# A fused adaLN block: GpSimd out of the opening, ScalarE in the query split, and waits chunk by chunk

**Profile.** One profiled execution on the slowest core, in us unless ns is written; L12 is line 12 of the kernel. 1 busy time (PEld: TensorE's weight loads), 2 busy tenths in 40 slices (PEclk: granted clock), 3 DMA queues, 4 the chain that ended last, 5 costly groups with the idle time before them and its releaser, 6 DMA issues.

```text
span 1181.4 us, 16695 instructions
## 1 busy us (share of the span) xinstructions
PE 1133.4 (96%) x6710; PEld 528.9 (45%) x6710; DVE 707.0 (60%) x1033; ACT 435.3 (37%) x727; POOL 367.1 (31%) x335
## 2 busy tenths in 40 slices
PE   4799999998999989999999999999999999999998
PEld 1344444453444444444444444444444444444443
DVE  4787988775778668896767979867532211111111
ACT  4567788785626342332421424324142200000000
POOL 3100100002106363564723717446242211111111
PEclk9999999999899999999999999999999999999999
DMA  6940231123011732223212212121121334445441
GB/s 222 335 122 35 86 108 71 38 72 107 10 63 72 248 118 88 72 72 108 76 49 82 101 69 94 65 107 43 72 81 52 140 112 167 167 167 177 173 158 65
DMA packets 52237, 125.94 MB, mean 107 GB/s; under 512 B 5216, under 2 KB 15456, under 8 KB 47040
## 3 DMA queue, kind: packets, MB, share of 16 engines
q1 hardware_dynamic: 52160, 124.87, 30.3%
HBM read 77.15 MB, written 47.71 MB: 106 GB/s over the span
## 4 chain that ended last, share of the span: by engine, by line
PE 82%; DVE 6%; issue 4%; ACT 3%; POOL 2%; DMA 2%; SPq 0%; POOLq 0%; ACTq 0%; DVEq 0%
PE bank L1211 25%; PE bank L1212 25%; PE bank L1213 25%; PE bank L1219 2%; DVE look_buf L970 2%; PE bank L1363 1%; PE bank L1405 1%; DVE w_ffn L970 1%; DMA w_ffn<-in_wmod 1%; DMA xg<-in_x 1%; PE bank L1281 1%; PE bank L1345 1%; DVE shared L989 0%; ACT shared L653 0%; ACT h L621 0%
## 5 line engine op out<-in xcount | busy, mean ns | idle before, releaser
L1211 PE MATMUL bank<-h,w_ffn 128*128 128x512 f16 (+1 forms) x528 | 200.4, 379 | 3.8 <-ACT qp L654 2.2
L577 POOL TENSOR_TENSOR shared<-hid_f,shared 128x512 f16<-128x512 f32 (+1 forms) x88 | 114.0, 1295 | 279.3 <-ACT shared L768 279.3
L1213 PE MATMUL bank<-h,w_ffn 128*128 128x512 f16 (+1 forms) x528 | 200.1, 379 | 0.0
L1212 PE MATMUL bank<-h,w_ffn 128*128 128x512 f16 (+1 forms) x528 | 200.1, 379 | 0.0
L768 ACT ACTIVATE shared<-hid_f 128x512 f16<-128x512 f32 (+1 forms) x88 | 55.6, 632 | 255.4 <-DVE hid_f L1136 250.7
L1143 DVE SCALAR_TENSOR_TENSOR shared<-bank,sc,gb_row 128x512 f32<-128x512 f32 x32 | 24.0, 750 | 205.2 <-PE bank L1213 205.2
L1136 DVE SCALAR_TENSOR_TENSOR hid_f<-bank,sc,shared 128x512 f32<-128x512 f32 (+1 forms) x88 | 65.7, 747 | 126.0 <-issue 82.8
L1211 PE MATMUL bank<-w_ffn 128*128 128x512 f16 x320 | 121.3, 379 | 0.0
L1213 PE MATMUL bank<-w_ffn 128*128 128x512 f16 x320 | 121.2, 379 | 0.0
L1212 PE MATMUL bank<-w_ffn 128*128 128x512 f16 x320 | 121.2, 379 | 0.0
L1211 PE MATMUL bank<-arena,h 128*128 128x512 f16 x256 | 98.7, 385 | 7.1 <-DVE arena L832 2.8
(11 more groups left out here) (222 smaller groups left out, 1946.0 us busy)
## 6 DMA issues: line engine op xcount, KB each, us to landing
hid_dram<-shared SPq DMA_DIRECT2D x80, 256.0 KB, 2.0
w_ffn<-hid_dram SPq DMA_DIRECT2D x8, 2560.0 KB, 9.6
xg<-in_x SPq DMA_DIRECT2D x16, 1024.0 KB, 7.0
qp_dram<-qp SPq DMA_DIRECT2D x8, 1024.0 KB, 4.9
x_dram<-xg SPq DMA_DIRECT2D x8, 1024.0 KB, 4.0
xg<-x_dram SPq DMA_DIRECT2D x8, 1024.0 KB, 4.8
out<-xg SPq DMA_DIRECT2D x7, 1024.0 KB, 11.7
qp<-qp_dram SPq DMA_DIRECT2D x6, 1024.0 KB, 5.2
```

Source lines behind the costliest of these rows:

```text
L577: pool.tensor_tensor(hid[0:m, e % HIDS, 1], hid_f[0:m, e % 2], hid[0:m, e % HIDS, 0], ALU.subtract).then_inc(hid_done, 1)
L1211: pe.matmul(dst, a_hi, b_hi, start=first, stop=False)
L1212: pe.matmul(dst, a_hi, b_lo, start=False, stop=False)
L1213: last = pe.matmul(dst, a_lo, b_hi, start=False, stop=end)
```

**Starting point.**

| what | value |
|---|---|
| median of 3 runs | 1183.91 us (1183.85 to 1184.39) |
| the profiled execution | 1183.39 us, its span 1181.4 us |
| TensorE busy | 1133.4 us (96%) |
| VectorE busy | 707.0 us (60%) |
| ScalarE busy | 435.3 us (37%) |
| GpSimd busy | 367.1 us (31%) |
| TensorE busy in 0 to 30 us of the span | 13.53 us |
| TensorE busy in 30 to 40, in 40 to 50 us | 6.11 us, 7.10 us |
| TensorE busy in 50 to 60, 60 to 70, 70 to 80 us | 10.00, 10.00, 9.42 us |
| VectorE busy in 30 to 40, in 40 to 50 us | 9.23 us, 9.30 us |

**Task.**

```python
mod = (silu(c) @ wmod)                 # 2 batches x 6 rows of 512: sa, ca, ga, sb, cb, gb
h = layernorm(x) * (1 + ca) + sa       # x is 2 x 2048 x 512, fp32
q, k, v = h @ q_w.T + q_b, h @ k_w.T + k_b, h @ v_w.T + v_b   # 16 heads of 32
qp, kp = elu(q) + 1, elu(k) + 1
kv = einsum("bhsd,bhse->bhde", kp, v)  # linear attention
z = einsum("bhsd,bhd->bhs", qp, kp.sum(axis=2))
x = x + clamp(ga) * ((qp @ kv / (z + 1e-6)) @ o_w.T + o_b)
h = layernorm(x) * (1 + cb) + sb
gate, up = h @ lut[gate_idx].T, h @ lut[up_idx].T             # 1376 columns, 16-entry table
x = x + clamp(gb) * ((silu(gate) * up) @ lut[down_idx].T)
```

**Modification.** The modulation rows are made in four column tiles instead of two (two chunks of the contraction in tiles of their own, summed by the matmul that turns the rows), and their largest value is taken after the turn. VectorE takes the lows of group 0's h from GpSimd and places them between the parts of the weight splits; ScalarE orders the highs ahead of the fp32 forms and makes the high of the query weight. The key's bias row has three levels on other rows, with one pair of instructions less, and stands behind the query's scale. The sums of group 1's x stand ahead of stage A on ScalarE, its load ahead of the first indices, and an early Exp loads its table. The first product of every group in both stages waits for h chunk by chunk, and GpSimd adds the output bias to x (xob) two steps later in group 6.

```diff
 C_SPLIT, C_INV_K, C_INV_V, C_INV_Q, C_NEG_Q, C_INV_G, C_HID, C_INV_D, C_INV_O, C_TMP = 16, 17, 18, 19, 20, 21, 22, 23, 24, 26
-SC_ALL = 28
+C_SPLIT_W, C_LOADED = 28, 31
+SC_ALL = 32
...
         modm = sb("modm", [P, 4, KC, BATCHES], F32)
+        mod_pick = sb("mod_pick", [P, 2, BATCHES], F32)
...
         look, wide_done, gu_ready, unpacked, down_ready = sems("look wide_done gu_ready unpacked down_ready")
+        picks_done, q_scaled, q_high = sems("picks_done q_scaled q_high")
...
             sp.dma_start(raw[2], chunked(qwT)).then_inc(raw_in[2], 16)
+            sp.dma_start(xg[:, 1], xv[1]).then_inc(x_in[1], 16)
             load_two(0)
-            sp.dma_start(xg[:, 1], xv[1]).then_inc(x_in[1], 16)
...
             link(pool.memset(kb_ones, 0.0))
-            for i in range(3):
+            for i in (0, 2, 3):
...
             norm_a(0)
-            def h_lo_a(n, par, c):
-                pool.wait_ge(h_f_done, 4 * n + c + 5)
-                pool.tensor_tensor(h[:, par, 1, c], h_f[:, c % 2], h[:, par, 0, c], ALU.subtract).then_inc(h_done, 1)
...
-            for c in range(KC):
-                h_lo_a(0, 0, c)
...
-            stage_a(6, 0, True, {2: [lambda: xob(0, 0)], 6: [lambda: qn_lo(0, 0), lambda: qn_lo(0, 1)],
+            stage_a(6, 0, True, {4: [lambda: xob(0, 0)], 6: [lambda: qn_lo(0, 0), lambda: qn_lo(0, 1)],
...
                         k_acts(g, o // 2)
-                    if more and o == SUM_SLOT:
+                    if more and g and o == SUM_SLOT:
...
             act.wait_ge(h1_ready, 1)
-            for c in range(KC):
-                h_a(0, 0, c)
+
+            def h_part(c, full):
+
+                if not full:
+                    act.wait_ge(xT_done, c + 1)
+                elif c >= 2:
+                    act.wait_ge(h_done, 4 + c - 1)
+                ins = act.activation(h_f[:, c % 2] if full else h[:, 0, 0, c], bank[c % 2][:], ACT.Identity,
+                                     bias=modm[:, 1, c, 0:1], scale=modm[:, 0, c, 0:1])
+                if full:
+                    ins.then_inc(h_f_done, 1)
+
+            for c, full in ((0, False), (0, True), (1, False), (1, True), (2, False), (3, False), (2, True), (3, True)):
+                h_part(c, full)
             w_bound(2, S_Q)
+            act.activation(c1(C_LOADED), head_sum[:, 0:1], ACT.Exp)
+            x_sums(1, 1)
+            act.wait_ge(q_scaled, 1)
+            act.activation(flat(whi[:, 2]), flat(raw[2]), ACT.Copy, scale=c1(C_SPLIT_W + 2)).then_inc(q_high, 1)
...
-            def weight(i, n, count, col):
-
+            def weight_scale(i, n, count, col):
...
                 pow2(n)
-                link(dve.tensor_scalar(c1(C_SPLIT), c1(C_INV + n), 2.0 ** 13, None, ALU.mult))
-                link(dve.tensor_scalar(flat(whi[:, i]), flat(raw[i]), c1(C_SPLIT), None, ALU.mult))
-                dve.scalar_tensor_tensor(flat(wlo[:, i]), flat(raw[i]), c1(C_SPLIT), flat(whi[:, i]),
-                                         ALU.mult, ALU.subtract).then_inc(w_split, 1)
+                link(dve.tensor_scalar(c1(C_SPLIT_W + i), c1(C_INV + n), 2.0 ** 13, None, ALU.mult))
...
+
+            def weight_high(i):
+                link(dve.tensor_scalar(flat(whi[:, i]), flat(raw[i]), c1(C_SPLIT_W + i), None, ALU.mult))
+
+            def weight_low(i):
+                dve.scalar_tensor_tensor(flat(wlo[:, i]), flat(raw[i]), c1(C_SPLIT_W + i), flat(whi[:, i]),
+                                         ALU.mult, ALU.subtract).then_inc(w_split, 1)
...
-            def mod_rows(i, n):
-
-                rows = 2 * HEAD
+            def mod_rows(i):
                 dve.wait_ge(mrows_done, i + 1)
-                dve.tensor_scalar(mod_row[i][0:rows], bank[MROW_BANK[i]][0:rows], head_sum[0:rows, H_AT:H_AT + 1], None, ALU.add).then_inc(mrow_done, 1)
-                dve.wait_ge(mrow_done, i + 1)
-                dve.tensor_reduce(c1(C_MAX + n)[0:rows], mod_row[i][0:rows], AX.X, ALU.max, apply_absolute_value=True).then_inc(mod_maxed, 1)
-
-            def mod_scale(i, n, count):
-                rows = 2 * HEAD
+                dve.tensor_scalar(mod_row[i], bank[MROW_BANK[i]][:], head_sum[:, H_AT:H_AT + 1], None, ALU.add).then_inc(mrow_done, 1)
+
+            def mod_scale(i, n, count, between=None):
                 cols = bank[MCOL_BANK[i]]
+                dve.wait_ge(mcols_done, i + 1)
+                dve.tensor_reduce(c1(C_MAX + n), cols[:, 0:2 * BATCHES * KC], AX.X, ALU.max, apply_absolute_value=True).then_inc(mod_maxed, 1)
+                if between:
+                    between()
                 dve.wait_ge(mod_reduced, count)
-                link(dve.tensor_reduce(c1(C_AMAX + n), cols[:, KC * rows:(KC + 1) * rows], AX.X, ALU.max))
+                link(dve.tensor_reduce(c1(C_AMAX + n), cols[:, P:2 * P], AX.X, ALU.max))
...
                 link(dve.tensor_scalar(c1(C_SPLIT), c1(C_INV + n), 2.0 ** 8, None, ALU.mult))
-                dve.wait_ge(mcols_done, i + 1)
-                src = cols[:, 0:KC * rows].rearrange("p (k s b r) -> p s k b r", k=KC, s=2, b=BATCHES)
+                src = cols[:, 0:2 * BATCHES * KC].rearrange("p (k s b) -> p s k b", k=KC, s=2)
                 for w in range(2):
-                    link(dve.tensor_scalar(modm[:, 2 * i + w], src[:, w, :, :, 0], c1(C_SPLIT), None, ALU.mult))
+                    link(dve.tensor_scalar(modm[:, 2 * i + w], src[:, w], c1(C_SPLIT), None, ALU.mult))
...
                 then(dve.tensor_copy(kb_parts, k_e))
-                for rows in (slice(HEAD, 2 * HEAD), slice(2 * HEAD, 4 * HEAD)):
+                for rows in (slice(2 * HEAD, 4 * HEAD), slice(3 * HEAD, 4 * HEAD)):
...
                     then(dve.tensor_copy(kb_parts[rows], k_e[rows]))
-                rows = slice(2 * HEAD, 4 * HEAD)
-                then(dve.tensor_tensor(k_e[rows], k_e[rows], kb_parts[rows], ALU.subtract))
-                then(dve.tensor_copy(kb_parts[rows], k_e[rows]))
...
+
+            def h_lo_a(n, par, c):
+                dve.wait_ge(h_f_done, 4 * n + c + 5)
+                dve.tensor_tensor(h[:, par, 1, c], h_f[:, c % 2], h[:, par, 0, c], ALU.subtract).then_inc(h_done, 1)
...
             stats_0()
+            dve.wait_ge(pool_step, 2)
+            dve.tensor_reduce(mod_pick[:], ident[:].rearrange("p (s h b r) -> p s b h r", s=2, h=2, b=BATCHES)[:, :, :, :, 0], AX.X, ALU.add).then_inc(picks_done, 1)
...
             dve.wait_ge(consts, 1)
-            mod_rows(0, S_H1)
-            mod_scale(0, S_H1, N_H1)
+            mod_rows(0)
+            mod_scale(0, S_H1, N_H1, lambda: weight_scale(0, S_K, N_K, C_INV_K))
...
             dve.wait_ge(raw_in[0], 16)
-            weight(0, S_K, N_K, C_INV_K)
+            weight_high(0)
+            weight_low(0)
             inverse(C_INV_K, S_K)
+            h_lo_a(0, 0, 0)
+            h_lo_a(0, 0, 1)
+            weight_scale(1, S_V, N_V, C_INV_V)
+            dve.sem_inc(v_ready, 1)
+            h_lo_a(0, 0, 2)
             dve.wait_ge(raw_in[1], 16)
-            weight(1, S_V, N_V, C_INV_V)
-            dve.sem_inc(v_ready, 1)
+            weight_high(1)
+            h_lo_a(0, 0, 3)
+            weight_low(1)
+            weight_scale(2, S_Q, N_Q, C_INV_Q)
+            dve.sem_inc(q_scaled, 1)
             k_bias()
-            dve.wait_ge(raw_in[2], 16)
-            weight(2, S_Q, N_Q, C_INV_Q)
...
             dve.sem_inc(q_ready, 1)
+            dve.wait_ge(q_high, 1)
+            weight_low(2)
...
-            def h_lo_a(n, par, c):
-                dve.wait_ge(h_f_done, 4 * n + c + 5)
-                dve.tensor_tensor(h[:, par, 1, c], h_f[:, c % 2], h[:, par, 0, c], ALU.subtract).then_inc(h_done, 1)
...
             dve.wait_ge(idx_in[0], 4 * 16)
-            stage_a(0, 0, True, LOOK_A[0], {4: [lambda: mod_rows(1, S_H2)], 5: [h2_scales]}, M_LATE)
+            stage_a(0, 0, True, LOOK_A[0], {4: [lambda: mod_rows(1)], 5: [h2_scales]}, M_LATE)
...
             def out_a(g, par, o):
-                if o == 0 and g:
-                    pe.wait_ge(h_done, 4 * g + 8)
...
                     return
-                last = three(bank[2 + o % 4][:], pairs, stop=not is_key)
+                for k, pair in enumerate(pairs):
+                    if o == 0:
+                        pe.wait_ge(h_done, 4 * g + 4 + k + 1)
+                    last = three(bank[2 + o % 4][:], [pair], k == 0, k == KC - 1 and not is_key)
...
                     for i, (weights, m) in enumerate(tiles):
-                        if k == 0:
-                            pe.wait_ge(mod_in[m], 16)
...
             def mod_rows(i, scale, shift):
-                small_rows(bank[MROW_BANK[i]], [(lambda k: silu_m[:, k], scale), (lambda k: silu_m[:, k], shift)], mrows_done)
+
+                for half in range(KC // 2):
+                    for at, m in enumerate((scale, scale, shift, shift)):
+                        k = 2 * half + at % 2
+                        if half == 0 and at % 2 == 0:
+                            pe.wait_ge(mod_in[m], 16)
```

(28 more changed lines are left out.)

**Effect.** Run time went down by 1.5%.

The changed kernel takes 1165.13 us (median of 4 runs, 1163.1 to 1166.0), beside 1183.88 us for the kernel before (median of 4, 1181.4 to 1184.39). The ratio is 0.9846, with a 95% interval of 0.9833 to 0.9860: about 18.2 us faster by that ratio, 18.8 by the medians. The forecast was 1174.6 us, 9.3 us faster, in a range from 1170.0 to 1180.0 us.

What follows compares the result with a forecast made beforehand. TensorE, busy 1133 of 1181 us, was taken to set the end through its stream of products. Gains of 5 + 2 + 1.6 + 1 = 9.6 us, a little claimed back by lookups, gave 1174.6 us, range 1170.0 to 1180.0.

Steps and rivals of the forecast that it cites:

- the waits at later group starts: Group starts after group 1: waits like the 1.6 us idle at 81.0 go, giving 1 to 1.5 us.
- the step from the modulation rows to the first product: Opening: the first product, tied to the end of a low at 28.7, comes about 3 us earlier.
- TensorE's stream sets the end: Whole kernel: TensorE is busy 1133 of 1181 us; only idle or slow passes taken out of its products count.
- The rows of modulation in four column tiles save 2.5 us: Opening, first pair of rows: 0.42 us a pass in two tiles, 0.11 in four; about 2.5 us saved.
- given back: Opening, path to the first product: the key maximum now stands before the scales, which gives back 0.7 us.
- The low of the key's split: Opening: VectorE gains 0.8 us on each of two lows, with GpSimd idle beside them.
- 3.3 us at the key's bias, 5 at the first key-value product: Opening: gains of 3.3 us at the bias, reached at 40.6 before, and 5 at the product, at 48.7.
- The second pair of rows saves 1.5 to 3 us: Behind the first key-value product: the same four tiles save 1.5 to 3 us on the second modulation rows.
- The 1.6 us of idle at group 1 goes: At 81.0 us: 1.6 us of idle goes, since nine passes can run before the last chunk.
- VectorE's lookups will claim some back: Behind the summed gains: the lookups of VectorE will claim a little back; no size given.

**Why the prediction was wrong.**

The direction was right. The forecast gain, 9.3 us, was half of what was measured, 18.2, and the time, 1165.1 us, fell below the range of 1170 to 1180. Two terms failed behind the opening: the waits at later group starts were put at 1 to 1.5 us and 5.7 us of them went, and the move of the output bias's addition was put at nothing and was worth 5.8 us alone. Inside the opening the step from the modulation rows to the first product failed: 3 us forecast, 0.7 measured.

**The main cause.** The kernel gained 18.2 us (18.6 in the traces), and about 11.5 of them lie behind 269 us of the span, where the forecast had 1 to 1.5 us. Two parts make them. One is a single token of the diff, which moves GpSimd's addition of the output bias from step 2 to step 4 of group 6. It lets the next group's mean, 0.19 us of work, pass an instruction that waited for x until 283.4 us and then ran 5.3 us. Alone on the kernel before it measured 5.8 us faster (ratio 0.9951, 0.9937 to 0.9964), and taking it alone out of the changed kernel made it 6.4 us slower. The other is the split of the waits for h: the first product of each group now waits for the first of four chunks and not for all. Alone it measured 10.5 us faster (ratio 0.9911, 0.9892 to 0.9929). In its trace, which is 11.3 us shorter, 7.7 us lie at the starts of five groups, and 2.6 us come from where the slower clock fell in the opening. With neither of the two, the changed opening alone measured 5.4 us faster (ratio 0.9954, 0.9937 to 0.9972).

Point by point:

- *TensorE's stream sets the end, so idle taken out of it counts in full.* Right. From 77 to 269 us the lead rose only at one group start, and from 550 us to the end it stays at 18.6 us.
- *The rows of modulation in four column tiles save 2.5 us.* The step itself held: they ended 2.2 us earlier, at 17.1 instead of 19.3. But the two paces that the forecast set side by side, 0.42 us a pass in two tiles and 0.11 in four, were read at different levels of the clock. At the faster level a pass took 0.22 us in two tiles (3.6 us for sixteen, in the kernel with only the addition moved) and 0.11 in four (3.64 for 32); at the slower level 0.42 in two and 0.30 in four (3.63 for twelve). The Trainium skill ("TensorE: Matmul & The Clock Gate", section "Packing small matmuls — row/col tiling") says that matmuls placed in different tiles of the array run concurrently. The traces agree.
- *Therefore the first product comes 3 us earlier.* Wrong: 28.05 instead of 28.72, 0.7 us. From the end of the rows to the writing of the scales it took 5.7 us (17.1 to 22.80) instead of 3.1 (19.3 to 22.44): 2.6 us were given back, where the forecast had 0.7. The turn of the rows became eight passes that took 1.84 us instead of four in 0.43, and the five steps of the key's scale stand ahead of the modulation's. So the scales came later than before, and VectorE puts a low of h ahead of the product. The low of the key's split did gain 0.8 us. The clock took part: in the kernel before, eight transposes took 1.09 us here. In the changed kernel the same eight took 1.92 us, the turn 1.84 where the same eight passes take 1.06 at 53.57 us, and products came every 0.43 us until 32.5 us, against 0.22 behind it.
- *3.3 us at the key's bias, 5 at the first key-value product.* Mis-sized: 0.8 and 3.1 us. The forecast did not charge the query's scale, now ahead of the bias at 1.1 us, and it started from a first product that was not 3 us early.
- *The second pair of rows saves 1.5 to 3 us.* It took 1.9 us (45.80 to 47.68) instead of 5.1 (49.02 to 54.16): 3.3. But part of the old 5.1 was the granted clock of 0.50 from 48.8 to 52.2; with the same two tiles at full clock it took 3.6 us in the kernel with only the addition moved. The saving by tiles is then 1.7 and that by clock 1.6.
- *The 1.6 us of idle at group 1 goes.* Right: the lead rose from 5.5 to 7.1 us there.
- *Like waits at later starts of groups give 1 to 1.5 us.* This is the term of the sum that failed, mis-sized by 4 us and more. Four later starts had idle rows of their own, 1.81, 2.25, 1.57 and 1.51 us, 7.1 in all, and 5.7 of it went. All of them stand in the table of TensorE's waits of the kernel before, but the forecast discounted them as if a late low would only move the wait. That happened once: 1.20 of the 1.81 us came back as a wait for the split output weights.
- *The addition of the output bias.* It was named in the change and put at nothing in the sum, without a reason; it was worth 5.8 us alone. The same table of waits showed 2.8 us for a key activation, whose place the forecast did not follow up, and the clock's row of the page showed one slower slice, but the 11.3 us that ScalarE waited for a 0.19 us mean went unnoticed, since the forecast priced the opening alone.
- *VectorE's lookups will claim some back.* Not seen: the lead did not shrink from 83 to 269 us.

**What to carry to other kernels.**

Price every hunk of a diff, a single moved step too, in the stretch where it acts: find what stands behind the moved instruction in its engine's queue, and what waits for that. A long instruction with a late operand costs its whole wait to short ones queued behind it, and the engine that shows the idle time is two steps away. Where each group's first product waits for all chunks of a tile that arrives in chunks, the idle row at its start can be counted nearly in full for each group that has one (7.3 of 8.8 us here, over five starts); and gains in an opening should be carried along the chain of waits to the first product before they are added up: here the rows ended 2.2 us earlier and the first product came only 0.7 us earlier.

**What the runs showed of the hardware that was not expected.**

GpSimd's instructions on 128x4 elements, the mean and variance of a group, took 0.19 to 0.20 us in one place and up to 3.46 us in another. In the changed kernel with the addition alone put back, the variance step and the scaled mean of group 3 read:

```profile
126.68 3.46 POOL L504 TENSOR_SCALAR sc<-stats 128x4 f32<-128x4 f32 x1 [4.76 <-ACT h L662]
130.21 1.01 POOL L506 TENSOR_TENSOR sc<-sc 128x4 f32<-128x4 f32 x1
131.41 3.28 POOL L509 TENSOR_TENSOR sc<-stats,sc 128x4 f32<-128x4 f32 x1 [0.18 <-POOL sc L506]
```

while VectorE ran its lookups without a break:

```profile
130.66 1.35 DVE L995 COPY_PREDICATED w_ffn<-qn,look_buf 128x1024 uint32<-128x1024 uint32 x1
131.92 1.30 DVE L995 COPY_PREDICATED look_buf<-qn,arena 128x1024 uint32<-128x1024 uint32 x1
133.12 0.78 DVE L992 TENSOR_SCALAR look_buf<-arena,tab_x,tab 128x1024 uint32<-128x1024 uint32 x1
133.83 0.80 DVE L992 TENSOR_SCALAR arena<-arena,tab_x,tab 128x1024 uint32<-128x1024 uint32 x1
```

The changed kernel has 1.97, 1.46 and 0.20 us for the same three, with the same lookups beside them, at starts 0.2 us later, and its ScalarE goes on at 130.83 and not at 134.72. The third of GpSimd's rows ended at 134.69, where VectorE's next lookup begins (134.66) behind the last of those above. The Trainium skill ("SBUF — State Buffer", section "Who interferes with whom") says that VectorE, in a two-port mode or with both inputs in SBUF, and GpSimd contend for a shared pair of ports, that whichever issues first holds it for its whole instruction, and that the other fully blocks. The trace agrees, as far as it shows long waits of small GpSimd instructions that end only where one of VectorE's does; but the second of the three took 1.01 us amid the same lookups, and no run here isolates the port. Which one wins seems to hang on some tenths of a microsecond, and here it cost 1.3 us of the lead.

The same port would explain the weights' lows in the opening, though no run isolates it either: beside GpSimd's lows of h two took 3.13 and 3.12 us, and all three take 2.35 us in the changed kernel, where GpSimd does nothing there.

The place of TensorE's slower stretches moves the time of the same instructions. In their traces, two kernels with an opening identical to the one before (only the addition moved, and only the waits split) were 2.6 us ahead at 59.77 us. Of this 0.9 us comes from the first pair of modulation rows, 4.9 or 5.1 us instead of 5.9, and 1.6 from the second pair, 3.6 instead of 5.1, with the 1.2 GHz level at 40 instead of 49 us. Why it fell elsewhere is open, and so is whether it does in every execution of these kernels.
